# Side tasks of a two-layer graph attention laid out anew over the steps; two value tiles of layer 0 made one graph ahead

## The diff under test

Every side task of both layers gets a new place. In layer 0 the values of tiles 0 and 1 are made one graph ahead (`off` 1, steps 34 to 38 and 43 to 47), so `v_sb` has two slots there and the head of the pass makes these two for the first graph. In layer 1 all values stay in their own graph. The number of matmuls, transposes and copies of a graph is the same as before. The diff also takes the unused index `i` out of `Graph`, which changes no instruction; that part is left out here.

```diff
-    for p, bank in enumerate((1, 2, 1) if layer else (2, 2, 1)):
-        step = GT * p + LAG_OUT
-        add("turn_out", p, -(step // STEPS), bank, step % STEPS, (1,))
-    add("qk", 3, 0, 2, 0, (3, 3, 3))
-    add("value", 0, 0, 1, 4, (5, 0, 4))
-    add("value", 1, 0, 0, 8, (4, 0, 5))
-    add("value", 2, 0, 2, 11, (5, 4))
-    add("value", 3, 0, 0, 13, (2, 5, 2))
-    add("qk", 4, 0, 2, 16, (3, 3, 3))
     if layer == 0:
-        add("qk", 5, 0, 1, 18, (2, 0, 4, 0, 3))
+        add("qk", 3, 0, 0, 0, (3, 3, 3))
+        add("value", 2, 0, 0, 6, (3, 0, 3, 0, 3))
+        add("qk", 4, 0, 1, 11, (3, 2, 2, 2))
+        add("turn_out", 2, -1, 0, 13, (1,))
+        add("qk", 5, 0, 2, 15, (3, 2, 2, 2))
+        add("value", 3, 0, 0, 16, (4, 0, 5))
+        add("turn_h", 0, 1, 1, 19, (1,))
+        add("turn_h", 1, 1, 0, 21, (1,))
+        add("turn_h", 2, 1, 1, 23, (1,))
+        add("turn_h", 3, 1, 0, 25, (1,))
+        add("qk", 0, 1, 0, 28, (5, 0, 4))
+        add("turn_out", 0, 0, 1, 29, (1,))
+        add("qk", 1, 1, 2, 31, (3, 3, 3))
+        add("value", 0, 1, 0, 34, (3, 0, 3, 0, 3))
+        add("qk", 2, 1, 1, 42, (3, 0, 3, 0, 3))
+        add("value", 1, 1, 2, 43, (3, 0, 3, 0, 3))
+        add("turn_out", 1, 0, 0, 45, (1,))
+    else:
+        add("qk", 3, 0, 0, 0, (3, 3, 3))
+        add("value", 0, 0, 1, 4, (5, 0, 4))
+        add("value", 1, 0, 0, 8, (5, 0, 4))
+        add("value", 2, 0, 1, 11, (5, 4))
+        add("turn_out", 2, -1, 0, 13, (1,))
+        add("qk", 4, 0, 2, 13, (3, 3, 3))
+        add("value", 3, 0, 1, 15, (3, 3, 3))
+        add("turn_a", 0, -1, 0, 16, (1,))
+        add("qk", 5, 0, 2, 18, (3, 2, 2, 2))
+        add("turn_a", 1, -1, 0, 20, (1,))
+        add("turn_a", 2, -1, 1, 22, (1,))
         add("turn_h", 0, 1, 0, 23, (1,))
-        add("turn_h", 1, 1, 2, 25, (1,))
-        add("turn_h", 2, 1, 1, 27, (1,))
-        add("turn_h", 3, 1, 0, 29, (1,))
-        add("qk", 0, 1, 1, 32, (3, 3, 3))
-        add("qk", 1, 1, 0, 36, (4, 0, 5))
-        add("qk", 2, 1, 1, 40, (2, 0, 2, 2, 1, 1, 1))
-    else:
-        add("turn_a", 0, -1, 1, 16, (1,))
-        add("turn_a", 1, -1, 0, 18, (1,))
-        add("qk", 5, 0, 1, 20, (4, 0, 5))
-        add("turn_a", 2, -1, 2, 22, (1,))
-        add("turn_h", 0, 1, 0, 23, (1,))
-        add("turn_a", 3, -1, 2, 25, (1,))
+        add("turn_a", 3, -1, 2, 24, (1,))
         add("turn_h", 1, 1, 1, 25, (1,))
-        add("turn_h", 2, 1, 0, 27, (1,))
-        add("turn_h", 3, 1, 2, 29, (1,))
-        add("project", 0, -1, 0, 30, (5, 4))
-        add("qk", 0, 1, 1, 32, (4, 5))
-        add("qk", 1, 1, 2, 34, (4, 0, 5))
-        add("project", 1, -1, 0, 38, (5, 0, 4))
-        add("project", 2, -1, 2, 42, (5, 4))
-        add("project", 3, -1, 1, 44, (5, 0, 4))
-        add("qk", 2, 1, 0, 45, (3, 2, 4))
+        add("turn_h", 2, 1, 0, 26, (1,))
+        add("project", 0, -1, 2, 27, (4, 5))
+        add("turn_h", 3, 1, 1, 28, (1,))
+        add("turn_out", 0, 0, 0, 29, (1,))
+        add("project", 1, -1, 1, 31, (5, 4))
+        add("qk", 0, 1, 2, 31, (4, 0, 5))
+        add("qk", 1, 1, 0, 34, (3, 0, 3, 0, 3))
+        add("project", 2, -1, 1, 40, (4, 0, 5))
+        add("project", 3, -1, 0, 43, (4, 5))
+        add("turn_out", 1, 0, 1, 45, (1,))
+        add("qk", 2, 1, 2, 46, (5, 4))
     tasks.sort()
@@ layer_pass @@
-    ahead = sum(kind == "qk" and off == 1 for _, kind, _, off, _ in side)
+
+    ahead = [(kind, k) for _, kind, k, off, _ in side if off == 1 and (kind == "value" or kind == "qk" and k > 1)]
+    V_SLOTS = 2 if first else 1
...
-        v_sb = sb("v_sb", [P, T, D])
+        v_sb = sb("v_sb", [P, V_SLOTS, T, D])
@@ ScalarE: upper_part, head @@
-                    nc.scalar.activation(v_sb[:, k, :], m_ps[:, bank, 0:D], ACT.Copy).then_inc(taken[kind], 1)
+                    nc.scalar.activation(v_sb[:, g.c % V_SLOTS, k, :], m_ps[:, bank, 0:D], ACT.Copy).then_inc(taken[kind], 1)
...
-                for k in range(2, ahead):
-                    upper_part("qk", k, g, bank_of("qk", k))
+                for kind, k in ahead:
+                    upper_part(kind, k, g, bank_of(kind, k))
@@ VectorE: head (lower_part writes v_sb by slot in the same way) @@
-                for k in range(2, ahead):
-                    lower_part("qk", k, g, bank_of("qk", k))
+                for kind, k in ahead:
+                    if kind == "qk":
+                        lower_part(kind, k, g, bank_of(kind, k))
@@ TensorE: weigh, head @@
-                    last = nc.tensor.matmul(o_ps[j * HD:(j + 1) * HD, :], v_sb[:, c, u * HD:(u + 1) * HD],
+                    last = nc.tensor.matmul(o_ps[j * HD:(j + 1) * HD, :], v_sb[:, g.c % V_SLOTS, c, u * HD:(u + 1) * HD],
                                             pt[:, u % PT_SLOTS, c, :], start=c == 0, stop=c == T - 1)
...
-                for k in range(ahead):
+                for k in range(2):
                     make("qk", k, g)
 
                 pe.wait_ge(w_split, len(names) + (1 if first else 0))
+                for kind, k in ahead:
+                    make(kind, k, g)
```

More of the change, by code:

```diff
@@ L67, with __init__ @@
 class Graph:
-    def __init__(self, c, i=None):
-        self.c, self.i = c, i
+    def __init__(self, c):
+        self.c = c
     def next(self):
-        return Graph(self.c + 1, self.i)
+        return Graph(self.c + 1)
     def prev(self):
-        return Graph(self.c - 1, self.i)
+        return Graph(self.c - 1)
     def exists(self):
-        return self.i is not None or 0 <= self.c < B
+        return 0 <= self.c < B
     def slot(self):
         return self.c % 2
-    def number(self):
-        return self.c if self.i is None else self.i * 2 + self.c
     def count(self, per_graph, more):
-        c = self.c * per_graph + more
-        assert self.i is None or c > 0, "a wait on zero"
-        return c if self.i is None else self.i * (2 * per_graph) + c
+        return self.c * per_graph + more
     def slot_count(self, by):
-        c = by * (self.c // 2 + 1)
-        return c if self.i is None else self.i * by + c
+        return by * (self.c // 2 + 1)
     def group_slot(self, g):
@@ L102, in group_count @@
     def group_count(self, g, by, back=0):
-        c = by * ((G * self.c + g - back) // 2 + 1)
-        return c if self.i is None else self.i * (G * by) + c
+        return by * ((G * self.c + g - back) // 2 + 1)
 def wait(eng, sem, value):
-    if not isinstance(value, int) or value > 0:
+    if value > 0:
         eng.wait_ge(sem, value)
@@ L287, in bank_free @@
                 _, kind0, k0, off, bank = side[at % len(side)]
-                before = Graph(job + off + at // len(side), graph.i)
+                before = Graph(job + off + at // len(side))
                 if bank == bank_of(kind, k) and before.exists():
@@ L301, in tasks_at @@
             for steps, kind, k, off, _ in side:
-                of = Graph(graph.c + off, graph.i)
+                of = Graph(graph.c + off)
                 if of.exists() and (step in steps if which is None else step == steps[which]):
@@ L338, in load_adj @@
                 wait(sp, masked_done, g.prev().count(STEPS, 0))
-                sp.dma_start(bias[:, g.slot()], adj[g.number()].rearrange("(t p) n -> p t n", p=P)
+                sp.dma_start(bias[:, g.slot()], adj[g.c].rearrange("(t p) n -> p t n", p=P)
                              ).then_inc(adj_loaded[g.slot()], 16)
@@ L344, in load_next @@
                 wait(sp, h_done, g.prev().count(T, t + 1))
-                sp.dma_start(x_next[:, t], x_in[g.number(), t * P:(t + 1) * P, :]).then_inc(next_loaded[t], 16)
+                sp.dma_start(x_next[:, t], x_in[g.c, t * P:(t + 1) * P, :]).then_inc(next_loaded[t], 16)
             def load_x(g):
@@ L350, in load_x @@
                     wait(sp, x_stored[t], g.count(16, 0))
-                    sp.dma_start(x_sb[:, t], x_in[g.number(), t * P:(t + 1) * P, :]).then_inc(x_loaded[t], 16)
+                    sp.dma_start(x_sb[:, t], x_in[g.c, t * P:(t + 1) * P, :]).then_inc(x_loaded[t], 16)
             def store_x(g):
@@ L359, in store_x @@
                         wait(sp, taken["project"], g.count(T, t + 1))
-                    sp.dma_start(x_out[g.number(), t * P:(t + 1) * P, :], x_sb[:, t]).then_inc(x_stored[t], 16)
+                    sp.dma_start(x_out[g.c, t * P:(t + 1) * P, :], x_sb[:, t]).then_inc(x_stored[t], 16)
             def stack(g, grp):
@@ L473, in add_row_bias @@
                 pool.wait_ge(x_loaded[t], g.count(16, 16))
-                if g.i is None and g.c == 0 and t == 0:
+                if g.c == 0 and t == 0:
                     pool.wait_ge(consts_in, 16 * CONSTS_IN)
@@ L550, in upper_part @@
                 elif kind == "value":
-                    nc.scalar.activation(v_sb[:, k, :], m_ps[:, bank, 0:D], ACT.Copy).then_inc(taken[kind], 1)
+                    nc.scalar.activation(v_sb[:, g.c % V_SLOTS, k, :], m_ps[:, bank, 0:D], ACT.Copy).then_inc(taken[kind], 1)
                 elif kind == "qk":
```

(8 more changed lines are left out.)

## The computation

```python
def layernorm(x): return (x - mean(x)) / sqrt(var(x) + 1e-5)

def layer_0(h, adj):           # H = 12 heads of HD = 32
    q, k, v = (split_heads(h @ W + b) for W, b in ((Wq, bq), (Wk, bk), (Wv, bv)))
    s = q @ k.T / sqrt(32) + beta * adj
    s = where(adj > 0, s, -9e15)
    return merge_heads(softmax(s) @ v)

def layer_1(h, adj):
    q, k, v = split_heads(h @ Wq.T), split_heads(h @ Wk.T), split_heads(h @ Wv.T + bv)
    s = q @ k.T * 384 ** -0.5 + (adj + adj)
    s = where(any(s != 0, axis=-1), s, -inf)
    return merge_heads(nan_to_num(softmax(s)) @ v) @ Wo.T + bo

x = x + layer_0(relu(layernorm(x)), adj)     # x (16, 512, 384), adj (16, 512, 512)
x = x + layer_1(relu(layernorm(x)), adj)
```

## Where the time went without the edit

| | |
|---|---|
| time, median of 3 (lowest to highest) | 2507.57 us (2505.73 to 2507.87) |
| the profiled execution: its time, its span | 2507.85 us, 2506.1 us |
| TensorE matmul busy | 2355.8 us (94%) |
| TensorE weight load busy (overlaps matmul) | 1678.5 us (67%) |
| ScalarE busy | 1984.1 us (79%) |
| VectorE busy | 1928.7 us (77%) |
| GpSimd busy | 1566.1 us (62%) |
| TensorE's clock granted, mean | 0.988 of full speed |

### Its profile

The page is one execution under the profiler, slowest core; times in us unless marked ns, Lnnn a source line. Parts: engine busy times, 40 slices in busy tenths (PEclk is TensorE's granted clock), DMA queues, the critical chain, the costliest instruction groups (busy, mean ns, idle before and its releaser), DMA issues.

```text
span 2506.1 us, 52578 instructions
## 1 busy us (share of the span) xinstructions
PE 2355.8 (94%) x15168; PEld 1678.5 (67%) x15168; DVE 1928.7 (77%) x4968; ACT 1984.1 (79%) x4648; POOL 1566.1 (62%) x2014
## 2 busy tenths in 40 slices
PE   6999999999999999999599999999999999999998
PEld 5666666666666666665466777667777677676775
DVE  4887787788777778877477878778787787777776
ACT  5888888888888888887477877878788787788875
POOL 5233443333344343331389888899888888889887
PEclk9999999999999999999799999999999999999999
DMA  5444344445334434432533434334343343523432
GB/s 153 106 114 103 100 129 124 114 106 131 106 99 109 131 106 124 113 88 66 166 94 70 112 106 131 94 79 115 106 131 89 75 125 106 131 76 83 129 77 64
DMA packets 168810, 268.24 MB, mean 107 GB/s; under 512 B 26192, under 2 KB 78416, under 8 KB 168528
## 3 DMA queue, kind: packets, MB, share of 16 engines
q1 hardware_dynamic: 168528, 264.87, 40.2%
HBM read 88.61 MB, written 25.17 MB: 45 GB/s over the span
## 4 chain that ended last, share of the span: by engine, by line
PE 45%; ACT 2%; POOL 2%; issue 1%; DVE 0%; SPq 0%; DMA 0%; ACTq 0%; DVEq 0%; POOLq 0%
PE m_ps L820 15%; PE t_ps L921 14%; PE o_ps L875 7%; PE s_ps L904 6%; ACT probs L617 1%; POOL halves L499 1%; POOL halves L494 1%; PE m_ps L858 1%; PE m_ps L836 1%; ACT pt L605 1%; PE m_ps L831 1%; SPq L371 0%; ACT h L536 0%; POOL x L476 0%; DMA x_next<-between_dram 0%
## 5 line engine op out<-in xcount | busy, mean ns | idle before, releaser
L804 DVE CUSTOM_DVE_ANT_0 masked<-s_ps,bias 128x512 f32<-128x512 f32 x1536 | 1049.5, 687 | 294.8 <-PE s_ps L904 256.6
L617 ACT ACTIVATE probs<-masked,neg_max 128x512 f32<-128x512 f32 x1536 | 1106.3, 721 | 196.6 <-DVE neg_max L804 177.0
L921 PEld LDWEIGHTS t_ps<-ident,probs 128*128 128x128 f32 x6144 | 717.2, 141 | 572.0 <-ACT probs L617 439.4
L921 PE MATMUL t_ps<-ident,probs 128*128 128x128 f32 x6144 | 961.5, 279 | 89.5 <-ACT probs L617 70.7
L605 ACT ACTIVATE pt<-t_ps 128x512 f32<-128x512 f32 x896 | 533.1, 595 | 238.2 <-PE t_ps L921 224.2
L904 PE MATMUL s_ps<-qk_stack 96*128 96x512 f32 x1536 | 667.7, 435 | 16.8 <-DVE neg_max L804 10.3
L494 POOL TENSOR_TENSOR halves<-masked 128x256 f32<-128x256 f32 x768 | 549.3, 735 | 108.4 <-DVE neg_max L804 89.6
L499 POOL TENSOR_TENSOR halves<-halves 128x512 f32<-128x512 f32 (+2 forms) x576 | 476.9, 828 | 45.2
L786 DVE COPY pt<-t_ps 128x512 f32<-128x512 f32 x640 | 438.7, 685 | 69.7 <-PE t_ps L921 66.0
L875 PE MATMUL o_ps<-pt,v_sb 128*32 128x512 f32 x3072 | 409.5, 607 | 1.7 <-issue 1.7
L485 POOL TENSOR_TENSOR x<-x,update 128x512 f32<-128x512 f32 x48 | 61.4, 1280 | 558.5 <-DVE update L755 558.5
(11 more groups left out here) (76 smaller groups left out, 2906.3 us busy)
## 6 DMA issues: line engine op xcount, KB each, us to landing
qk_stack<-qk_parts SPq DMA_DIRECT2D x1152, 128.0 KB, 2.3
bias<-in_adj_dram SPq DMA_DIRECT2D x32, 1024.0 KB, 8.0
x_next<-in_x_dram SPq DMA_DIRECT2D x64, 192.0 KB, 3.3
x<-in_x_dram SPq DMA_DIRECT2D x64, 192.0 KB, 2.9
between_dram<-x SPq DMA_DIRECT2D x64, 192.0 KB, 2.1
x_next<-between_dram SPq DMA_DIRECT2D x64, 192.0 KB, 3.4
x<-between_dram SPq DMA_DIRECT2D x64, 192.0 KB, 3.1
out_dram<-x SPq DMA_DIRECT2D x64, 192.0 KB, 3.6
```

Source lines behind the costliest of these rows:

```text
L617: nc.scalar.activation(probs[:, n % 4, :], masked[:, n % 4, :], ACT.Exp, bias=neg_max[:, g.slot(), u, t:t + 1], scale=-1.0, accum_out=sums ...
L804: nc.vector.tensor_tensor_reduce(out=masked[:, n % 4, :], in0=s_ps[:, n % 2, :], in1=bias[:, g.slot(), t, :], scale=negate, scalar=BIG, op ...
L921: last = nc.tensor.transpose(t_ps[:, n % T_BANKS, c * P:(c + 1) * P], probs[:, n % 4, c * P:(c + 1) * P], ident[:])
```

## Timing with the edit

The kernel now needs 2.6% less time.

The changed kernel takes 2440.81 us (median of 4, 2439.7 to 2444.35) against 2507.72 us before (median of 4); the ratio is 0.9735, 95% interval 0.9723 to 0.9746.

The account below looks back on a forecast made before the run. TensorE was taken to bound both layers. 2507.6 - 29 - 5 - 13 + 5 + 3 - 2 gave about 2467 us, with about 3 us for bank waits 2470 us; range 2448 to 2498 us.

Parts of the forecast that it names:

- What bounds the kernel: Both layers: TensorE bounds, busy for 94% of the span; no work is removed, matmuls move into steps where it ran dry.
- The dry stretch of layer 0, turn_h moved under four weighings: Layer 0, steps 23 to 31: turn_h at 19 to 25 lays some 2 us more TensorE work under the same ScalarE work.
- Two thirds of layer 0's visible waits, 29 us: Layer 0: about two thirds of its 44.6 us of TensorE waits go, some 29 us.
- The latency that a wait lays bare, 0.1 us each or 5 us: Layer 0: each of 78 waits also exposes an estimated 0.1 us of pipeline latency, 5 us more saved.
- Layer 1, 8 us: Layer 1: half of the 27.2 us exponential waits go, 13 us, less some 5 us of new waits.
- The edges, +3 us for the head and -2 us for the tail: Head gains two value tiles, about 3 us; layer 1's tail gives about 2 us back.
- 3 us for banks that turn over every three steps: About 3 us added for new waits on banks that now turn over every three steps.
- The other side, ScalarE falling behind from step 14 on and 2540 us: Both layers, steps 14 to 28: crowded ScalarE delays exponentials, 1 us net loss in each of 32 graphs; slower, chance 0.06.

## Looking back

### Why the prediction was right in direction and wrong in size

**The main cause of the measured outcome** is where layer 0 makes the four transposes of the normed rows (turn_h) and, right behind them, the three projections that read them. A graph is 48 steps. In the nine steps around the turn_h ScalarE has four extra norm activations and four extra copies beside its exponentials, and is busy for 11.9 of 12.0 us. Before, TensorE had 78 matmuls to do in them and waited. Now the stretch holds four weighings (the products of transposed probabilities and values, 1.0 us each) and not two, TensorE has 91 matmuls to do, and it does not wait inside it. With only the turn_h put back to steps 23 to 29, and these three projections four steps later with them, the changed kernel took 2472.1 us instead of 2440.8: 31 of the 67 us, for the block as a whole. The rest: layer 1's places 17 us net (2458.0 us with layer 0's alone), the two value tiles made one graph ahead 9 us (2449.5 us without them), about 4 us for the other places in layer 0, and about 5 us that the turn_h and the value tiles give only together (2486.1 us with both put back).

**What bounds the kernel: right.** The forecast said that TensorE bounds both layers, that no work is removed, and that the gain is waits in steps where it ran dry. TensorE went from 94% to 96% busy on the same number of matmuls, 15168.

**The dry stretch of layer 0, turn_h moved under four weighings: right, with its mechanism.** The forecast was that 2 us more TensorE work a graph would lie under the same ScalarE work; undoing it cost 2.16 us a graph, and the waits of before came back at the same three steps.

**Two thirds of layer 0's visible waits, 29 us: too small.** The waits of its transposes fell from 45.9 us (whole layer) to 10.4 us, so by 35.5. The forecast filled the thin steps 42 to 47 but did not follow the waits that come right behind them, 1.18 us a graph at steps 0 and 1, to their end: they went altogether. The values ahead are only a part of this. Made ahead alone in the kernel before, they brought 8.7 us.

**The latency that a wait lays bare, 0.1 us each or 5 us: the step that failed most.** Beside the waits that the profile shows as idle time, the forecast counted 0.1 us for each, which shows as busy time instead. No run shows the 0.1 us. What this term stands for is the fall of TensorE's busy time at equal work: some 15 us in layer 0, once the 3.1 us of matmuls that moved ahead of the layer are left out, and 7.2 us in layer 1, for which nothing had been counted. So 22 us stand against 5, which is 17 of the 29 us by which the forecast fell short. In layer 0 the waits of the transposes went from 81 to 24, so 15 / 57 = 0.26 us each, well over twice the estimate. The trace of the kernel before holds it. Rows of one graph in layer 0, first a step without a wait, then a step with one, each up to the next scores:

```profile
650.66 0.48 PE L904 MATMUL s_ps<-qk_stack 96*128 96x512 f32 x1
650.98 0.60 PE L921 MATMUL t_ps<-ident,probs 128*128 128x128 f32 x4
651.34 0.48 PE L904 MATMUL s_ps<-qk_stack 96*128 96x512 f32 x1
...
652.34 0.48 PE L904 MATMUL s_ps<-qk_stack 96*128 96x512 f32 x1
653.60 0.66 PE L921 MATMUL t_ps<-ident,probs 128*128 128x128 f32 x4 [0.78 <-ACT probs L617]
654.01 0.48 PE L904 MATMUL s_ps<-qk_stack 96*128 96x512 f32 x1
```

Unbroken, the transposes start 0.32 us after the scores and the next scores 0.68 us after the same point; with the wait it is 1.26 and 1.67 us. The wait cost 0.99 us, of which the idle column shows 0.78. Of the other 0.21 us, the scores' modelled duration of 0.48 us covers 0.16, and the transposes take 0.05 us longer behind the wait. A wait short enough to be covered in this way shows no idle time at all. The Trainium skill says in "Perfetto Trace Analysis", section "Tensor Engine Instruction (MATMUL, LD_WEIGHTS)", that the end time of a TensorE instruction is estimated from its size and not observed. The traces agree: over the whole kernel the busy time moved by 19.2 us at the same count of matmuls.

**Layer 1, 8 us: too small; measured 20 to 24.** The forecast had 13 us less of waits for the exponential and 5 us of new ones. The waits of the transposes for the exponential fell from 36.0 to 12.9 us, and those for VectorE's copies rose from 2.2 to 13.3 us, so 12 us in all; the uncounted 7.2 us of busy time and some 4 us of other waits come on top. That a projection now fills steps 27 and 28 fits the runs: with everything from step 23 on put back, layer 1 took as long as with its old places (1253.0 against 1253.7 us), and the waits for the exponential rose to 30.0 us. Which of the tasks behind step 23 does it was not tried.

**The edges, +3 us for the head and -2 us for the tail: both off.** The part ahead of the first scores grew by 4.1 us in these traces. But 3.1 us of that are matmuls that layer 0 no longer makes, so they are no loss, as the forecast had counted them. The change of layer took 1.9 us more. The part behind the last scores became 4.5 us longer and not 2 us shorter; most of this goes with TensorE's clock, as the last section shows.

**3 us for banks that turn over every three steps: did not appear.** In the steady part of the changed kernel TensorE waits for exponentials, for copies of the transposed probabilities and, 0.25 us four times, for VectorE's read of the scores, never for a bank of the side tasks. The Trainium skill's advice in "Perfetto Trace Analysis", section "Matmuls", to rotate independent groups through PSUM banks, is kept by three banks here.

**The other side, ScalarE falling behind from step 14 on and 2540 us: did not happen.** The one regular wait for an exponential that is left in layer 0 is 0.52 us at step 28.

### What to carry to other kernels

Where a side engine limits a stretch, as ScalarE did the nine steps of 12.0 us here, its length is fixed until the bounding engine is full in it too, and the cheap gain is to lay work of the bounding engine under it that has to be done anyway: here the weighings, fixed by the pipeline, with the ScalarE-heavy tasks moved to them and not the other way round. Cost a wait of TensorE by the distance from start to start less that of the same instructions without a wait, not by the idle column: here 0.99 us against 0.78. And count what leaves a stretch as well as what enters its neighbour: 3.1 us of matmuls only changed sides here. When work is taken out of a place to fill another, ask whether the place it leaves runs dry: the two value tiles alone brought 0.49 us a graph of the 1.22 us that they saved at steps 0 to 3.

### What the runs showed of the hardware that had not been expected

In the tail of the changed kernel TensorE ran at half of its clock. Busy time and clock for the first nine matmuls of a projection after the last graph (columns as above), and for the stretch that opens the same projection in the kernel whose layer 1 is old from step 23 on:

```profile
2421.98:2427.03 5.05, 2.70 (x13) 2.06 (x13) 2.23 (x4) 1.96 (x4) 0.00 (x0) 0.64 0.02 3
2427.03:2430.07 3.04, 3.04 (x9) 3.04 (x10) 0.00 (x0) 0.00 (x0) 0.00 (x0) 0.50 0.00 0
2430.07:2435.80 5.73, 5.08 (x28) 4.61 (x27) 1.67 (x3) 0.00 (x0) 0.00 (x0) 0.99 0.19 69
```
```profile
2440.11:2445.03 4.92, 2.35 (x17) 1.67 (x17) 1.86 (x4) 1.63 (x4) 0.64 (x1) 1.00 0.01 3
2445.03:2452.00 6.97, 6.32 (x34) 6.01 (x35) 2.54 (x5) 0.11 (x1) 0.00 (x0) 1.00 0.16 56
```

Nine matmuls took 3.04 us at a granted clock of 0.50, the lower of its two levels (1.2 GHz), where they start 0.17 to 0.18 us apart, 1.6 us for nine, at full clock. The fall came earlier, 12.57 us after the last scores, and up to it the two kernels look alike:

```profile
2410.83:2423.40 12.57, 7.21 (x55) 3.27 (x53) 6.51 (x15) 4.14 (x10) 10.28 (x13) 1.00 0.25 80
```
```profile
2431.40:2443.97 12.57, 7.57 (x59) 3.86 (x59) 6.31 (x13) 3.80 (x9) 8.53 (x11) 1.00 0.25 80
```

The first is the changed kernel, whose clock then fell, the second the one that kept full clock. TensorE waited on the chain of transposes and copies of the last graph in both, never for more than 1.19 us at a time. The eight traces sort by layer 1's places behind step 23 (the part from the last scores to the end, and the mean granted clock in it):

| kernel | layer 1 from step 23 on | us | clock |
|---|---|---|---|
| before | old | 23.6 | 1.00 |
| values ahead alone | old | 23.6 | 1.00 |
| layer 1 old from step 23 on | old | 24.1 | 0.99 |
| new places in layer 0 only | old | 25.0 | 0.93 |
| whole change | new | 28.1 | 0.88 |
| both put back in layer 0 | new | 28.2 | 0.88 |
| turn_h late | new | 30.0 | 0.82 |
| values not ahead | new | 30.1 | 0.83 |

So the longer part behind the last scores comes with the new places of layer 1, and its length goes with the clock. Without the clock the two kinds differ little: in the changed kernel the first transposes that wait behind the last scores start 2.35 us after them, in the kernel before 1.43 us. Each row is one execution, and what in these places brings the clock down stays open.

The same happened once inside layer 0 of the kernel before, in the odd graph of 74.9 us, about 3 us longer than its neighbours. TensorE waited 2.20 us for VectorE's copy there and then ran for 3.42 us at a granted clock of 0.50:

```profile
828.82 1.08 PE L921 MATMUL t_ps<-ident,probs 128*128 128x128 f32 x4 [2.20 <-DVE pt L786]
```
```profile
828.73:832.15 3.42, 3.33 (x13) 2.87 (x13) 2.22 (x6) 1.52 (x4) 0.00 (x0) 0.50 0.90 310
```

So about 3 of layer 0's 54 us in the two traces are this one event, and not a wait that the old places bring in every graph.
